# Order of the events of an attention loop, written out by hand as strings

## The chip, the cores and the metric

One core of one Trainium2 chip runs the whole program. The metric is the device time of that core in microseconds (us). Five engines run their own instruction streams in order and meet at semaphores: TensorE (PE, with its weight loads as PEld), VectorE (DVE), ScalarE (ACT), GpSimd (POOL) and SyncE (SP, which here issues most DMAs).

## What is computed

A transformer block: attention with 16 heads of 8 over 4 sequences of 1024 tokens of width 128, rotary embedding and a causal mask, residual and layer norm; then a layer of 8 experts with a gate of which each token uses 2, residual and layer norm.

```python
Q, K, V = (proj(W_Q), proj(W_K), proj(W_V))
Q = _apply_rope(Q, cos, sin)
K = _apply_rope(K, cos, sin)
scores = jnp.einsum('bhsd,bhtd->bhst', Q, K) / jnp.sqrt(jnp.float32(D_K))
scores = jnp.where(causal[None, None], scores, -jnp.inf)
attn = jax.nn.softmax(scores, axis=-1)
out = jnp.einsum('bhst,bhtd->bhsd', attn, V)
...
x = _layernorm(x + _L0_attn_ref(x, ...), axis=-1)
# experts: softmax of the gate, top 2, weights renormalised
h = jax.nn.gelu(jnp.einsum('bsf,efh->bseh', x, W1) + b1)
expert_out = jnp.einsum('bseh,ehf->bsef', h, W2) + b2[None, None]
x = _layernorm(x + jnp.einsum('bsef,bse->bsf', expert_out, selected), axis=-1)
```

## The kernel before

The program has three stages. Up to about 66 us it projects and rotates Q and K and stores them, split in bfloat16 parts, as stacks in HBM. Then comes the attention loop, to about 557 us. Last are the experts: 71 tiles of 128 token-expert pairs, fetched by expert, with a short closing norm.

**Units and steps.** The loop works on 16 units: a batch and a group of 4 heads each, so four units make a batch. A unit has 12 steps; step k is one block of 128 keys against up to 512 queries, and the widths of the steps are 512, 384, 256, 128 for the first half of the queries (steps 0 to 3) and 512 five times, 384, 256, 128 for the second half (steps 4 to 11). What one unit needs:

- **A items**, 40 a unit: PE computes scores of 128 queries once more (L717, with a mask added by L712 and L714 on the diagonal) into one bank of a ring of three PSUM banks; DVE takes the row maximum of that bank (L1217), 256 to 512 columns wide, and frees it. The A items of unit u+1 run during unit u.
- **SPLIT** (POOL, L1448 to L1454) splits the maxima of half a unit into three bfloat16 parts, **MT** (PE, L727) transposes them through the ring, DVE copies them out (L1224), and **MROWS** (SP, L574) writes them by DMA into rows of the query stack, so that the scores come out with the maximum taken off.
- **QK**, two slots a step: PE's scores of two heads (L747) into a bank pair of that slot, then ACT's exponential (L884). The next score in the same slot waits until the exponential before it is done.
- POOL masks the diagonal steps (0 to 3 and 8 to 11) of the exponentials (L1505).
- **PV** (PE, L767), one a step, adds the exponentials times V into one bank; **EV** (ACT, L894) copies that bank out after steps 3 and 11, and **OT** (PE L776, DVE L1230 and L1232) transposes it back through the ring and divides.
- **LOAD** (SP) fetches the stacks of a coming unit, **VX** (POOL) sets up its V.

When a batch's four units are done, a **chain** of 27 links works on it during the next four units: transposes T1 and T2, output projection WO, statistics LNM, variance LNV on POOL, root LNR (DVE, L1038 to L1049), normalising LNA on POOL, the gate LG, its softmax and choice RA to RF, and 16 indirect stores SC (POOL, L1497). T1, WO, T2, LG and RK go through the ring as well. The chain of the last batch follows after the loop, with three events of it ahead in the last unit.

**What sets the order.** `schedule()` writes one list of all events. Every engine walks this one list and issues its own part of each event, in that order, with waits on semaphores. So a place in the list sets the order on each engine, but events that share no engine don't order each other. The events that go through the ring of three banks (A, MT, OT, T1, WO, T2, LG, RK) are numbered in the list's order: writer r waits until DVE has read r-3. Before, the order comes from a rule by steps: two scores of the coming step with the step's share of A items halved between them (`a_quota()` deals the 40 items out by the widths of the steps), then the PV of the step before, then the small events at fixed steps, then one link of the chain.

Of the kernel before, what the change touches and what calls it, by code (L numbers as in the profile page):

```python
# [27 lines left out]
B, S, D = 4, 1024, 128  # L28
# [5 lines left out]
NG = H // GH  # L34
# [64 lines left out]
NU = B * NG  # L99
# [12 lines left out]
AHEAD = {8: "T1", 9: "WO", 10: "LNM"}  # L112
# [4 lines left out]
def a_quota():  # L117

    work = [st[3] for st in B_STEPS]
    return [NA * sum(work[:i + 1]) // sum(work) for i in range(len(work))]  # L120


def schedule():
# [7 lines left out]
    quota = a_quota()  # L131
    ev = []
    ev.append(("VX", 0))
    first = next(k for k in range(NB) if quota[k] >= A_HALF)
# [25 lines left out]

    for u in range(NU):
        for k in range(NB):
            step = u * NB + k
            items = []
            if u + 1 < NU:
                items = [("A", u + 1, n) for n in range(quota[k - 1] if k else 0, quota[k])]
            half = len(items) // 2
            if step + 1 < NU * NB:
                ev.append(("QK", 2 * step + 2))
            ev += items[:half]  # L170
            if step + 1 < NU * NB:
                ev.append(("QK", 2 * step + 3))
            ev += items[half:]
            if u + 1 < NU and k in (first, NB - 1):
                ev.append(("SPLIT", u + 1, int(k == NB - 1)))
            if step:
                ev.append(("PV", step - 1))
                if (step - 1) % NB in C_LAST:
                    ev.append(("EV", 2 * ((step - 1) // NB) + C_LAST.index((step - 1) % NB)))
            for back in (0, 1):  # L180

                if step >= 3 and (step - 3) % NB == C_LAST[back]:
                    ev.append(("OT", 2 * ((step - 3) // NB) + back))
            if k == 2 and u + 2 < NU:
                ev.append(("LOAD", u + 2))
            if k == 5 and u + 1 < NU:
                ev.append(("VX", u + 1))
            if k == first + 1 and u + 1 < NU:
                ev += [("MT", u + 1, 0), ("MROWS", u + 1, 0)]
            if k == 0:  # L190
                ev += [("MT", u, 1), ("MROWS", u, 1)]
            if u >= NG:
                ev += after(u // NG - 1).get(u % NG * NB + k, [])
            if u == NU - 1 and k in AHEAD:
                ev.append((AHEAD[k], B - 1, 0))
# [1396 lines left out]
```

How the kernel before makes its waits and increments, by code:

```python
        @block.sync  # L471
# [8 lines left out]
            def fill_rows(b, n):  # L480
                sp.dma_start(stack_q[b:b + n, :, MROW // 8].rearrange("b c p n -> p (b c) n"),
                             fill[:, 0:1, 0:CH].broadcast_to([P, 2 * n, CH])).then_inc(fills[min(b, 1)], 16)
                sp.dma_start(stack_k[b:b + n, MROW // 8].rearrange("b p n -> p b n"),
                             fill[:, 1:2, :].broadcast_to([P, n, S])).then_inc(fills[min(b, 1)], 16)
            for b in range(1, B):
                sp.dma_start(xT_sb[:, b * S:(b + 1) * S], xT[:, b * S:(b + 1) * S]).then_inc(xT_in[b + 1], 16)
                if b == 1:
                    sp.wait_ge(fill_set, 2)
                    fill_rows(0, 1)
            sp.dma_start(id_sb[:, :], ident).then_inc(loads, 16)
            sp.dma_start(half_f[:, :, :], halves).then_inc(loads, 16)
# [16 lines left out]
                    dst = stack_k[b, zs, :, i * CH:(i + 1) * CH] if w_ else stack_q[b, i, zs]  # L510
                    sp.dma_start(dst.rearrange("z p n -> p z n"),
                                 parts[:, i, part, w_, :].unsqueeze(1).broadcast_to([P, len(blocks), CH])
                                 ).then_inc(stored[i][part], 16)
            sp.wait_ge(stacks_clear, 1)
            def load_unit(b, g):
# [11 lines left out]
            for c in range(NCH + 1):  # L529
                if c < NCH:
                    sp.wait_ge(part_done, first_part(c))
                    store(c, 0)
                if c == 3:
                    sp.wait_ge(fills[0], 16 * 2)
```

## Time and profile before

| | us |
|---|---|
| median of 3 runs | 746.32 |
| lowest, highest | 744.93, 746.68 |
| profiled execution: span from its first to its last instruction | 742.1 |
| in it: the attention loop | some 66 to 557 |
| busy: PE, DVE, ACT, POOL | 650.9, 585.0, 439.6, 340.6 |

The profile is of one execution; what lies around its span isn't shown by it, and the median of the runs is 4.2 us above it. Busy time of PE is modelled for the ends of matmuls. The loop is regular: units with no chain beside them take the same time one after the other, and units with a chain repeat by four.

### The profile page before, as it was taken

To read this page: it belongs to the slowest core of one execution; us is meant where nothing else is said; L and a number is where in the kernel's file an instruction comes from. 1 tells how busy PE (TensorE), PEld (TensorE's weight loads), DVE (VectorE), ACT (ScalarE), POOL (GpSimd) and SP (SyncE) were. 2 spreads that over 40 slices of the span, in tenths; PEclk is the share of its full clock that TensorE was granted. 3 is DMA by queue.
4 is the path that set the end of the run, shared out by engine and by line. 5 is a ranking of instruction groups with operands and counts; after the bars stand their busy time and mean duration, and the time that the engine had idled before them with its cause. 6 is when DMAs were issued, how large, how long until landed. Compare 5 with 4: busy or idle time off the path is not lost.

```text
span 742.1 us, 16777 instructions
## 1 busy us (share of the span) xinstructions
PE 650.9 (88%) x5543; PEld 348.2 (47%) x5543; DVE 585.0 (79%) x1454; ACT 439.6 (59%) x835; POOL 340.6 (46%) x659
## 2 busy tenths in 40 slices
PE   7978999999989999998899999889887888999970
PEld 3444333333434333343333333433226887999970
DVE  8978788888897988888899889899756783455485
ACT  2433666676556567664656765556673655666745
POOL 4962142242162448517145751724670367755540
PEclk9995899999999999999999999999997999999995
DMA  8894329110101012010011211100016668899955
GB/s 290 272 304 164 114 84 245 52 40 14 52 2 51 8 54 84 20 52 23 29 31 37 86 35 29 51 2 3 24 34 182 173 177 236 263 255 265 271 206 170
DMA packets 60037, 83.19 MB, mean 112 GB/s; under 512 B 9250, under 2 KB 38312, under 8 KB 59952
## 3 DMA queue, kind: packets, MB, share of 16 engines
q1 hardware_dynamic: 55632, 73.58, 33.0%
q0 software_dynamic: 4320, 8.53, 3.2%
q8 instruction: 47, 0.77, 0.4%
q14 instruction: 38, 0.31, 0.1%
HBM read 55.37 MB, written 26.77 MB: 111 GB/s over the span
## 4 chain that ended last, share of the span: by engine, by line
PE 53%; DVE 30%; issue 6%; DMA 3%; POOL 2%; ACT 2%; SPq 2%; ACTq 0%; POOLq 0%; DVEq 0%
DVE mx L1217 17%; PE banks L767 15%; PE banks L717 9%; PE banks L747 6%; PE banks L826 5%; PE banks L837 5%; PE banks L776 3%; PE banks L712 2%; PE banks L659 2%; ACT region L884 2%; DMA region<-pairs 1%; PE banks L674 1%; PE banks L806 1%; PE banks L783 1%; PE banks L727 1%
## 5 line engine op out<-in xcount | busy, mean ns | idle before, releaser
L1217 DVE TENSOR_REDUCE mx<-banks 128x1 f32<-128x512 f32 (+3 forms) x640 | 364.7, 631 | 42.4 <-PE banks L717 40.2
L884 ACT ACTIVATE region<-banks 128x1024 f32<-128x1024 f32 (+3 forms) x256 | 201.0, 842 | 132.4 <-PE banks L747 132.3
L717 PE MATMUL banks<-region 64*128 64x512 bf16 (+3 forms) x768 | 185.4, 336 | 12.6 <-DVE mx L1217 10.3
L747 PE MATMUL banks<-region 64*128 64x512 bf16 (+3 forms) x768 | 138.3, 336 | 8.6 <-ACT region L884 5.8
L767 PE MATMUL banks<-region 128*32 128x512 f32 (+3 forms) x1024 | 118.8, 538 | 0.1
L884 ACT ACTIVATE cs_sb<-banks 128x1024 f32<-128x1024 f32 (+2 forms) x128 | 91.7, 758 | 42.6 <-PE banks L747 42.0
L1514 POOL DMA_INDIRECT results<-region,dest x71 | 70.1, 987 | 77.1 <-DVE region L1362 69.8
L712 PE MATMUL banks<-mask_sb,half_sb 64*128 64x128 bf16 (+1 forms) x384 | 81.2, 246 | 22.4 <-DVE mx L1217 18.4
L1505 POOL TENSOR_SCALAR_AFFINE_SELECT region<-region 128x256 f32<-128x256 f32 x160 | 63.7, 406 | 80.0 <-ACT region L884 78.1
L1505 POOL TENSOR_SCALAR_AFFINE_SELECT cs_sb<-cs_sb 128x256 f32<-128x256 f32 x96 | 38.0, 407 | 125.2 <-ACT cs_sb L884 124.3
L747 PEld LDWEIGHTS banks<-region 64*128 64x128 bf16 x768 | 41.9, 94 | 107.5 <-issue 42.3
L717 PEld LDWEIGHTS banks<-region 64*128 64x128 bf16 x768 | 62.0, 97 | 48.2 <-DVE mx L1217 35.5
L826 PE MATMUL banks<-w_sb,region 128*128 x568 | 77.6, 281 | 6.7 <-issue 3.8
L919 ACT ACTIVATE region<-banks,w1e 128x128 f32<-128x128 f32 x284 | 81.4, 376 | 1.4 <-PE banks L837 1.3
L837 PE MATMUL banks<-region,w1e 128*128 128x128 f32 x568 | 77.2, 280 | 0.7 <-ACT region L911 0.7
L826 PEld LDWEIGHTS banks<-w_sb,region 128*128 128x128 f32 x568 | 69.8, 194 | 10.2 <-issue 10.1
L1497 POOL DMA_INDIRECT pairs<-xT_sb,slot x64 | 63.1, 986 | 23.7 <-issue 13.3
L837 PEld LDWEIGHTS banks<-region,w1e 128*128 128x128 f32 x568 | 71.0, 197 | 1.5 <-ACT region L911 1.5
L1362 DVE SCALAR_TENSOR_TENSOR region<-banks,region 128x128 f32<-128x128 f32 x71 | 24.9, 350 | 56.8 <-PE banks L826 56.0
L714 PE MATMUL banks<-mask_sb,half_sb 64*128 64x64 bf16 (+1 forms) x384 | 68.6, 205 | 0.0
L712 PEld LDWEIGHTS banks<-mask_sb,half_sb 64*128 64x128 bf16 x384 | 34.4, 96 | 59.9 <-DVE mx L1217 46.1
L911 ACT COPY region<-banks 128x128 f32<-128x128 f32 x71 | 18.8, 265 | 62.2 <-PE banks L846 61.6
(203 smaller groups left out, 706.8 us busy)
## 6 DMA issues: line engine op xcount, KB each, us to landing
w1e<-in_w SPq DMA_DIRECT2D x71, 322.0 KB
region<-stack_q SPq DMA_DIRECT2D x64, 112.0 KB
region<-stack_k SPq DMA_DIRECT2D x32, 224.0 KB
region<-pairs SPq DMA_DIRECT2D x71, 66.0 KB
stack_q<-x_sb SPq DMA_DIRECT2D x8, 384.0 KB, 3.7
stack_k<-x_sb SPq DMA_DIRECT2D x8, 384.0 KB, 5.0
region<-results SPq DMA_DIRECT2D x6, 512.0 KB, 5.6
stack_q<-x_sb SPq DMA_DIRECT2D x8, 256.0 KB, 3.6
```

Of the source, the lines that this page charges most:

```text
L712: mm(view[:, :, n - P:n], half_sb[rows, 0, :], mask_sb[rows, 0, 0:k, :], start=True, stop=False, skip_group_check=True)
L714: mm(view[:, :, n - P // 2:n], half_sb[rows, 1, :], mask_sb[rows, 1, 0:k, P // 2:P], start=False, stop=False, skip_group_check=True)
L717: last = mm(ring[:, bank, m * n:(m + 1) * n], qst[rows, v % NG, sb_ // 4, slot_, sb_ % 4 * P:(sb_ % 4 + 1) * P], kst[rows, v % NG, slot_, ...
L747: last = mm(score[:, slot_, par, 0:n], kst[rows, u % NG, slot_, j * P:(j + 1) * P], qst[rows, u % NG, c, slot_, s0 - c * CH:s0 - c * CH + ...
L767: last = mm(pv[32 * h:32 * h + 32, s0 - c * CH:s0 - c * CH + n], vx[:, u % NG, j, h, :], probs[(2 * e[1] + slot_) % 6][:, par, 0:n], start ...
L826: last = mm(down[k % 2], hg[:, k % 2, hc * P:(hc + 1) * P], w2_sb[:, bass.ds(e, 1), hc, :].rearrange("p a n -> p (a n)"), start=(hc == 0), ...
L837: last = mm(hidden[k % 2][:, hc * P:(hc + 1) * P], w1e[:, k, hc * P:(hc + 1) * P], xgT[:, k % 2, :], start=(hc == 0), stop=(hc == HC - 1), ...
L884: nc.scalar.activation(probs[i % 6][:, :, 0:n], score[:, i % 2, :, 0:n], ACT.Exp, scale=SCALE).then_inc(exp_done, 1)
L919: nc.scalar.activation(hg[:, k % 2, cols], hidden[k % 2][:, cols], ACT.Gelu_apprx_tanh, bias=w1e[:, k, HID + hc:HID + hc + 1]).then_inc(ge ...
L1217: read(v.tensor_reduce(dst, src, AX.X, ALU.max, negate=True))
L1505: pp.affine_select(out=block_, in_=block_, compare_op=ALU.is_ge, fill=0.0, base=0, pattern=[[0, 2], [1, P]], channel_multiplier=-1).then_i ...
L1514: pp.indirect_dma_start(out=results, out_offset=bass.IndirectOffsetOnAxis(ap=dest[:, k, :], axis=0), in_=ys[:, k, :], in_offset=None, boun ...
```

## The change

The rule by steps goes, with `a_quota()`, and a table of seven strings takes its place: one for the first unit, one for the other units without a chain ("plain"), four for the units with a chain ("after0" to "after3"), and one for the last. Each letter takes the next event of its kind from a list: a is an A item, q a QK, p a PV, e EV, o OT, s SPLIT, m MT, r MROWS, l LOAD, v VX, c the next link of the chain, t the early tile table (TA), and n one of the last batch's events ahead of time. Spaces mean nothing. The order within a kind stays. What the events do, their number, the buffers and all waits are the same. A unit's string need not hold its 40 A items: items move across the joins of units, and the chain's links are no longer one a step.

```diff
-AHEAD = {8: "T1", 9: "WO", 10: "LNM"}
+AHEAD = ("T1", "WO", "LNM")
...
-def a_quota():
-
-    work = [st[3] for st in B_STEPS]
-    return [NA * sum(work[:i + 1]) // sum(work) for i in range(len(work))]
...
+ORDER = {
...
+    "plain": (
+        "a qaaqea qpmaaapaqaa qpaq qaqaap qraqaeapam qaaqapa qsaaqapa qlqaap qavaapqaarap qqaasp "
+        "qaaq qaqapoo "
+    ),
+    "after0": (
+        "aveaaapmaaa qoaqa qapaaaq qpqaaspca qapqaeacr qaaqvca qacaaqopcc qaaqlcap qaqmcp "
+        "qacraqp qaaqp qaacpqa qaapqaa "
+    ),
+    "after1": (
+        "qeapsaaaapaaaamcqrac qaqaap qaqc qaapcaccqca qeamvoacqapac qasrpaaq qaoqccpac qpaqa "
+        "qapqcaaal qpcaq qaaqapa qaappeaqaascaa "
+    ),
...
+    "last": (
+        "p qq qemqc qpcqp qqop qpectqccc qpcqp qccqp qoqr qpq qpqn qqpcppnecon "
+    ),
+}
...
-            if step + 1 < NU * NB:
-                ev.append(("QK", 2 * step + 2))
-            ev += items[:half]
-            if step + 1 < NU * NB:
-                ev.append(("QK", 2 * step + 3))
-            ev += items[half:]
-            if u + 1 < NU and k in (first, NB - 1):
-                ev.append(("SPLIT", u + 1, int(k == NB - 1)))
-            if step:
-                ev.append(("PV", step - 1))
...
+        kind = "last" if u == NU - 1 else f"after{u % NG}" if u >= NG else "plain" if u else "first"
+        for letter in ORDER[kind].replace(" ", ""):
+            if to_come[letter]:
+                ev.append(to_come[letter].pop(0))
+    assert not any(to_come.values())
```

Two places show how instructions move. Line numbers in the new program are 12 higher. The first is PE in the third unit, around the scores of the 128-wide step 3 and of step 4 behind it. L767 is PV, L776 OT, L747 a score, L712, L714 and L717 one masked A item. Before:

```order
L717 MATMUL banks<-region 128x512
L767 MATMUL banks<-region 32x384 x4
L776 MATMUL banks<-id_sb,ot 128x128 x4
L747 MATMUL banks<-region 128x512 x4
L712 MATMUL banks<-mask_sb,half_sb 128x128
L714 MATMUL banks<-mask_sb,half_sb 128x64
L717 MATMUL banks<-region 128x512
L767 MATMUL banks<-cs_sb,region 32x256 x4
```

The same place now:

```order
L779 MATMUL banks<-region 32x384 x4
L724 MATMUL banks<-mask_sb,half_sb 128x128
L726 MATMUL banks<-mask_sb,half_sb 128x64
L729 MATMUL banks<-region 128x512
L759 MATMUL banks<-region 128x128 x2
L759 MATMUL banks<-region 128x512 x2
L724 MATMUL banks<-mask_sb,half_sb 128x128
L726 MATMUL banks<-mask_sb,half_sb 128x64
L729 MATMUL banks<-region 128x512
L759 MATMUL banks<-region 128x512 x2
L729 MATMUL banks<-region 128x512 x2
L779 MATMUL banks<-cs_sb,region 32x256 x4
```

Both scores of step 4 stood side by side with one A item behind them; now one A item stands between them, two behind, and the second score of step 3 has come next to the first of step 4, while OT has moved elsewhere.

The second place is DVE in the fifth unit, at the layer norm's root of the first finished batch (L1302 are its statistics, L1038 to L1049 the root with its Newton steps, L1224 the copy behind MT). Before:

```order
L1302 BN_STATS stats<-y 128x6 x4
L1217 TENSOR_REDUCE mx<-banks 128x1 x5
L1038 TENSOR_SCALAR rstd<-dev 128x8
L1040 TENSOR_SCALAR rstd<-rstd 128x8
L1045 TENSOR_TENSOR nwt<-rstd 128x8
L1047 SCALAR_TENSOR_TENSOR nwt<-nwt,dev 128x8
L1049 SCALAR_TENSOR_TENSOR rstd<-nwt,rstd 128x8
L1217 TENSOR_REDUCE mx<-banks 128x1 x2
L1221 TENSOR_TENSOR mx<-mx 128x4x4
```

Now, ten rows at the same work:

```order
L1314 BN_STATS stats<-y 128x6 x8
L1229 TENSOR_REDUCE mx<-banks 128x1 x4
L1236 COPY mparts<-banks 48x128
L1050 TENSOR_SCALAR rstd<-dev 128x8
L1052 TENSOR_SCALAR rstd<-rstd 128x8
L1057 TENSOR_TENSOR nwt<-rstd 128x8
L1059 SCALAR_TENSOR_TENSOR nwt<-nwt,dev 128x8
L1061 SCALAR_TENSOR_TENSOR rstd<-nwt,rstd 128x8
L1229 TENSOR_REDUCE mx<-banks 128x1
L1057 TENSOR_TENSOR nwt<-rstd 128x8
```

PE's rows that lie beside this root now are a transpose MT, a 512-wide PV, a score and the A items behind it:

```order
L739 MATMUL banks<-idb_sb,msp 96x128
L779 MATMUL banks<-region 32x512 x4
L759 MATMUL banks<-region 128x384 x2
L724 MATMUL banks<-mask_sb,half_sb 128x128
L726 MATMUL banks<-mask_sb,half_sb 128x64
L729 MATMUL banks<-region 128x384
```

The root stood at the end of the unit, with the last reductions of the coming unit's maxima between its two parts; now it stands three steps earlier, the statistics of both halves are in one piece, and one A item is between its parts.

## Rows read from the trace of the kernel before

**Rows 1.** Windows by stage; columns in the first line, counts in brackets.
```profile
core 0: us, PE busy (x) PEld busy (x) DVE busy (x) ACT busy (x) POOL busy (x), PEclk, DMA share, GB/s
81.58:192.10 110.52, 102.74 (x1002) 39.07 (x1003) 97.27 (x189) 75.60 (x105) 33.48 (x100) 1.00 0.31 90
...
204.30:330.54 126.24, 115.07 (x1054) 46.58 (x1052) 110.64 (x246) 77.70 (x107) 60.39 (x145) 0.97 0.12 40
...
456.80:511.50 54.70, 48.50 (x445) 20.51 (x444) 49.26 (x124) 31.21 (x45) 24.96 (x69) 0.97 0.06 19
```

**Rows 2.** Costliest lines, 109 to 136.64: busy, mean ns | idle before, its releaser.
```profile
L1217 DVE TENSOR_REDUCE mx<-banks 128x1 f32<-128x512 f32 (+3 forms) x40 | 22.8, 631 | 2.7 <-PE banks L717 2.7
```

**Rows 3.** Timeline of DVE in units without a chain: start, us, [idle before].
```profile
123.89 3.08 DVE L1217 TENSOR_REDUCE mx<-banks 128x1 f32<-128x512 f32 x5 [0.38 <-PE banks L717]
...
129.60 1.29 DVE L1217 TENSOR_REDUCE mx<-banks 128x2 f32<-128x512 f32 x2 [0.26 <-PE banks L717]
...
132.97 1.75 DVE L1217 TENSOR_REDUCE mx<-banks 128x1 f32<-128x384 f32 x3 [0.27 <-PE banks L717]
...
135.53 0.69 DVE L1217 TENSOR_REDUCE mx<-banks 128x1 f32<-128x512 f32 x1 [0.25 <-PE banks L717]
136.83 0.69 DVE L1217 TENSOR_REDUCE mx<-banks 128x1 f32<-128x512 f32 x1 [0.61 <-PE banks L717]
```

**Rows 4.** Timeline of PE in the same units.
```profile
119.34 1.07 PE L767 MATMUL banks<-region 128*32 128x512 f32 x8
...
130.49 0.23 PE L727 MATMUL banks<-idb_sb,msp 128*96 128x128 bf16 x1 [0.52 <-POOL msp L1454]
...
134.59 0.61 PE L747 MATMUL banks<-region 64*128 64x512 bf16 x4
```

**Rows 5.** Waits of the whole span: who for whom, us in total, times, longest.
```profile
PEld banks L747 <- ACT region L884: 34.8, 57, 0.8
...
PE banks L727 <- POOL msp L1454: 4.9, 9, 0.9
```

**Rows 6.** Timeline of DVE at the root of the first batch.
```profile
216.53 0.16 DVE L1045 TENSOR_TENSOR nwt<-rstd 128x8 f32<-128x8 f32 x1
...
217.57 0.17 DVE L1049 SCALAR_TENSOR_TENSOR rstd<-nwt,rstd 128x8 f32<-128x8 f32 x1
...
223.14 1.75 DVE L1217 TENSOR_REDUCE mx<-banks 128x1 f32<-128x384 f32 x3 [1.39 <-PE banks L717]
```

**Rows 7.** Timeline of PE there.
```profile
215.86 0.28 PE L712 MATMUL banks<-mask_sb,half_sb 64*128 64x256 bf16 x1 [0.61 <-DVE mx L1217]
...
218.25 0.28 PE L712 MATMUL banks<-mask_sb,half_sb 64*128 64x256 bf16 x1 [1.24 <-DVE mx L1217]
```

**Rows 8.** Windows of 1 us there; the granted clock is the column after the engines.
```profile
219.00:220.00 1.00, 1.00 (x18) 0.73 (x11) 0.84 (x3) 0.77 (x2) 1.00 (x2) 0.53 0.00 0
...
223.00:224.00 1.00, 1.00 (x14) 0.31 (x11) 0.86 (x2) 0.58 (x2) 1.00 (x3) 1.00 0.33 109
```

**Rows 9.** Windows of 5 us there.
```profile
220.00:225.00 5.00, 5.00 (x45) 2.09 (x41) 3.34 (x7) 1.68 (x4) 5.00 (x9) 0.75 0.18 53
225.00:230.00 5.00, 4.65 (x48) 2.59 (x46) 3.88 (x9) 4.37 (x5) 1.66 (x5) 1.00 0.38 136
230.00:235.00 5.00, 4.71 (x39) 2.11 (x31) 3.94 (x9) 2.79 (x4) 0.78 (x4) 0.77 0.01 2
235.00:240.00 5.00, 4.81 (x37) 1.83 (x33) 3.66 (x10) 2.39 (x4) 0.00 (x0) 0.89 0.01 2
```

**Rows 10.** Lines by shape, 204.30 to 330.54: the 512-wide exponentials of two heads.
```profile
L884 ACT ACTIVATE region<-banks 128x1024 f32<-128x1024 f32 x32 | 31.1, 1028 | 19.5 <-PE banks L747 19.5
```

**Rows 11.** Timeline of DVE at the end of the loop.
```profile
555.30 0.69 DVE L1287 TENSOR_TENSOR y<-banks,x_sb 128x512 f32<-128x512 f32 x1 [1.72 <-PE banks L806]
556.03 0.88 DVE L1302 BATCH_NORM_STATS2 stats<-y 128x6 f32<-128x128 f32 x4
...
559.08 0.26 DVE L1230 RECIPROCAL rden<-banks 128x16 f32<-128x16 f32 x1 [2.17 <-PE banks L776]
```

More of the change, by code:

```diff
@@ L159, in after @@
         return plan
-    for u in range(NU):
[L162 to L167, printed above, removed]
-            if step + 1 < NU * NB:
-                ev.append(("QK", 2 * step + 2))
-            ev += items[:half]
-            if step + 1 < NU * NB:
-                ev.append(("QK", 2 * step + 3))
-            ev += items[half:]
-            if u + 1 < NU and k in (first, NB - 1):
-                ev.append(("SPLIT", u + 1, int(k == NB - 1)))
-            if step:
-                ev.append(("PV", step - 1))
[L178 to L195, printed above, removed]
-            if u == NU - 1 and k == 4:
-                ev.append(("TA",))
@@ L198, in schedule @@
-    last = NU * NB - 1
-    ev += [("PV", last), ("EV", 2 * NU - 1), ("OT", 2 * NU - 1)]
+    chain = [e for bt in range(B - 1) for _, events in sorted(after(bt).items()) for e in events]
+    to_come = {
+        "a": [("A", u, i) for u in range(1, NU) for i in range(NA)],
+        "q": [("QK", i) for i in range(2, 2 * NU * NB)],
+        "p": [("PV", step) for step in range(NU * NB)],
+        "e": [("EV", n) for n in range(2 * NU)],
+        "o": [("OT", n) for n in range(2 * NU)],
+        "s": [("SPLIT", u, half) for u in range(1, NU) for half in (0, 1)],
+        "m": [("MT", 0, 1)] + [("MT", u, half) for u in range(1, NU) for half in (0, 1)],
+        "r": [("MROWS", 0, 1)] + [("MROWS", u, half) for u in range(1, NU) for half in (0, 1)],
+        "l": [("LOAD", u) for u in range(2, NU)],
+        "v": [("VX", u) for u in range(1, NU)],
+        "c": chain,
+        "n": [(kind, B - 1, 0) for kind in AHEAD],
+        "t": [("TA",)],
+    }
@@ L200, in schedule @@
+    for u in range(NU):
+        kind = "last" if u == NU - 1 else f"after{u % NG}" if u >= NG else "plain" if u else "first"
[3 more added lines that the diff above has]
+    assert not any(to_come.values())
     ev.append(("END",))
-    ahead = [(kind, B - 1, 0) for kind in AHEAD.values()]
+    ahead = [(kind, B - 1, 0) for kind in AHEAD]
     for i, (_, events) in enumerate(sorted(after(B - 1).items())):
```

15 lines of the change are left out of this document (13 added, 2 removed).

## Prediction

> **What bounds the kernel now.** I read the windows by stage first, then the costliest lines of one undisturbed unit, then VectorE's timeline through that unit, and last the places where its idle time is largest. [rows 1] shows three pieces of the attention loop. In the four unit lengths of 27.63 us from 81.58 to 192.10, VectorE (DVE) is busy 97.27 of 110.52 us, which is 88%. In a stretch of four units with the work on a finished batch in it (204.30 to 330.54) it is busy 110.64 of 126.24 us, again 88%. ScalarE (ACT) has 75.60 and 77.70 us of work in the same stretches, so it is no bound as a sum. PE shows 93% and 91%, but the end of a matmul is modelled in these rows, so this isn't all streaming. I take DVE as the engine that sets the loop's pace: what the loop can win is its idle time, and nothing else. That is 13.25 us in the first piece, 15.60 us in the period of four units (the next period, to 456.80, looks the same) and 5.44 us in the last piece.
>
> [rows 2] says what DVE does: one unit has 40 row-maximum reductions (L1217), 22.8 us, and the idle time before them, 2.7 us, ends with PE's score matmul (L717) each time. So DVE isn't late because it has too much to do there; the next bank is not filled yet. A run of five 512-wide reductions takes 3.08 us [rows 3], 0.616 us each, and with three ring banks PE can be at most three reductions, 1.85 us, ahead. Whatever PE does between two writers of the ring for longer than that, waits included, DVE pays.
>
> **The change part by part.** No instruction of the loop is added or taken away: 640 A items, 384 scores (QK), 192 PV steps and the chains of three batches are the same before and after. Only their order on each engine is new, and all of it is priced through DVE's idle time. The counts below are from the order of the events of the units 0 to 14. The two places shown from the order are those of (a), on PE, and of (c), on DVE and PE.
>
> (a) *The hole at the shortest score.* In step 3 of each unit the rule gave one A item, with both scores of the next step side by side ahead of it. The PE row at 134.59 has these four score matmuls in one piece [rows 4], and DVE then idles 0.25 us and 0.61 us, before the reductions at 135.53 and 136.83 [rows 3]: 0.86 us a unit, 15 units, 12.9 us. The new order puts one A item between the two scores of that next step and two behind them. I take half as won, 6.5 us, since the next line makes new pairs; the ends are 0 and 12.9.
>
> (b) *The join of two units.* The transpose MT of the second half of the maxima waits 0.52 us at 130.49 for POOL's split [rows 4], nine such waits make 4.9 us [rows 5], and DVE idles 0.26 us near it, before the reduction at 129.60 [rows 3]. On POOL that split stood behind the masks of step 0, which themselves wait for ACT. In the new order it stands ahead of the masks of step 11 in the plain units and in two of four later ones, and behind those of step 0 as before in the others. 0.26 us times 15 units is 3.9 us; between 0 and 3.9 I take half, 2.
>
> (c) *The root of the layer norm.* The second part of the Newton steps, six small DVE operations from 216.53 to 217.74 [rows 6], came with the ring full and nothing but A items next on PE: PE waited 0.61 and then 1.24 us for DVE [rows 7]. The granted clock then stands at 0.53 in the next window that it shows below 1 and is back at 1.00 four microseconds later [rows 8]; that is the 1.2 GHz level. While it was low DVE idled 1.39 us before the reduction at 223.14 [rows 6]. Over the 20 us from 220 to 240, with a second dip at 230 to 240, DVE is busy 14.82 us [rows 9], where 88% would be 17.6: 2.8 us a batch. The new order moves the root three steps earlier, into steps with 512-wide PV, and puts MT, a PV and two A items beside it on PE. Three batches at 2.8 us are 8.4; between 0 and 8.4 I take 6.
>
> (d) *PV followed by a score.* A 512-wide PV takes PE 1.07 us [rows 4], and the score that follows it keeps the next A item back further; after such places DVE idles 0.27 us (132.97) and 0.38 us (123.89) [rows 3]. This succession, between two writers of the ring, stood 105 times and now stands 72 times, since an A item is put between. 33 fewer at 0.25 us is 8.2 us. The bounds are 0 and 33 times 0.38, 12.5 us; I take 8.
>
> (e) *Scores side by side.* The price is on the other side: two or more scores without a ring writer between them stood 16 times (that of (a), once in each unit) and now 61 times. The second score of a slot must wait until the exponential two scores back has read its bank, 1.03 us for a 512-wide one [rows 10]. If the ring is full that is less than the 1.85 us of cover and costs nothing; at the worst it costs what (a) shows, 0.86 us. I take 0.20 us, nearer to nothing, because (a) is a place where the ring was also fed by one item only. 45 times 0.20 is 9 us lost; the bounds are 0 and 39.
>
> (f) *Long runs.* Between two scores there were never more than three A items; now there are runs of 8 and 9 at six joins. ACT gets no work there for some 5 us. It can afford that, with 35 to 48 us free in the stretches of [rows 1]; I cost it at nothing by that cover. If the cover is gone it turns up in (e). DMA issues (LOAD, MROWS) keep their order on SP but for one unit in four, where a LOAD stands behind the next unit's MROWS and still several steps ahead of its use: nothing.
>
> (g) *The tail.* The ahead-of-time events of the last batch (T1, WO, LNM of its first half) move to the end of the last unit. Before they sat in idle time: DVE idles 1.72 us ahead of the residual add at 555.30 and 2.17 us ahead of OT's reciprocal at 559.08 [rows 11]. Now the first half's WO is issued after the last PV, and LNM (0.88 us [rows 11]) after the last OT. That can delay the last transposes by a part of it: 0 to 1.6 us, I take 0.5. Behind the loop nothing else changes; the expert stage moves with it.
>
> Sum: 6.5 + 2 + 6 + 8 - 9 - 0.5 = 13 us won. The profiled execution spans 742.1 us; the median of the runs, 746.3, is 4.2 us above it, and nothing in the change touches what lies around the span. So about 733 us.
>
> **The rivals.** *Slower: scores side by side starve the ring.* Price (e) at the mean of 0.61 and 0.86, 0.735 us: 33 us lost against 22 won by (a) to (d) less (g), some 757 us. It decides from 22 / 45 = 0.49 us a pair on. For it speaks that PE issues in order, so a score waiting for ACT holds back A items that could go, and that PE's weight loads already wait 34.8 us for the exponentials in the first slot set, 57 times at up to 0.8 us [rows 5]. Against it: ACT has a third of its time free.
>
> *Much faster: the ring never runs dry.* (a) to (d) at their upper ends, 12.9 + 3.9 + 8.4 + 12.5, (e) at 0.1 us, 4.5: 33 us won, 713 us. It would take two thirds of the 50 us idle that [rows 1] and its repeat period hold, which is much for a three-bank ring.
>
> *The clock falls at the long runs.* In a run of 8 or 9 A items PE mostly waits for DVE. Rows show what follows two such waits, 0.61 and 1.24 us: the lower clock level [rows 7, 8], and 1.39 us of DVE idle plus what is around it, 2.8 us with the second dip. With one such dip at each of the six long runs, and at the moved root again, (c) is lost and six times 1.4 us more: 13 - 6 - 8 = -1, about 747. The Trainium skill ("TensorE: Matmul & The Clock Gate", section "HAM oscillation — how this bites in real kernels") says that an engine left idle between groups of matmuls is throttled and pays the warm-up again at every group; the rows at 217 to 223 agree. By that rule the runs would undo the gain.
>
> *It changes nothing*: the idle time only moves within a unit, since DVE's and PE's work are the same; also 746.
>
> **How the numbers follow.** The forecast, won 7 to 20 us, has a chance of 0.42; much faster 0.13; no change, by the clock or by idle time that only moves, 0.19, of which 0.09 is a gain over 0.3%; slower 0.26. What a measurement of this kernel can tell from no change is about 0.3%, 2.2 us. So faster 0.42 + 0.13 + 0.09 = 0.64, same 0.10, slower 0.26. The likeliest time is 733. The range from 713 to 757 reaches to both rivals and leaves out some 0.06 below and 0.13 above.
>
> **What would show it.** DVE's busy share in the loop should rise from 0.88 to about 0.90, units without a chain should take near 26.8 us and the period of four near 122. Step (a) is right if the idle time of 0.61 us after the shortest score is gone, (b) if the wait of L727's successor for POOL is gone, (c) if the granted clock stays at 1.00 around the root. If PE's score matmuls wait more for ACT than before, and DVE's idle time before the reductions has grown, the slower rival is right. If the clock column shows new dips at the unit joins, the third is. If the loop is shorter but the time is not, (g) was priced wrongly.

## The result and the profile after

The changed kernel takes 702.84 us (median of 4 runs, 699.19 to 705.31) against 746.50 us (744.93 to 753.98) of the kernel before: a ratio of 0.940 with an interval of 0.934 to 0.946. That is 43.7 us won, where 13 were forecast, and the time lies below the forecast's range of 713 to 757 us. The profiled execution takes 705.31 us and spans 702.9, 39.2 less than before.

The windows by stage, cut at the ends of units (columns as in [rows 1]: three plain units, the first and the second period of four units, the last two units before the final one):

```profile
100.87:175.68 74.81, 72.37 (x749) 29.14 (x748) 71.17 (x140) 57.18 (x79) 24.91 (x75) 1.00 0.34 95
207.21:321.47 114.26, 110.70 (x1053) 45.64 (x1052) 108.44 (x244) 78.84 (x108) 60.10 (x145) 1.00 0.14 44
321.47:436.55 115.08, 111.74 (x1053) 45.91 (x1052) 108.58 (x245) 78.76 (x108) 60.01 (x145) 0.99 0.13 44
436.55:495.30 58.75, 56.64 (x523) 23.28 (x522) 54.93 (x127) 39.62 (x55) 26.91 (x69) 0.97 0.08 24
```

DVE runs the same instructions, and its share of the loop went from 88% to 94%. The idle time of a period fell from 15.60 to about 6 us. Its busy time fell as well, from 404.25 to 397.01 us over the 15 units named below. That fits fewer and longer runs of reductions: one alone takes 0.69 us and five in a row 3.08 us [rows 3], which is 0.60 us for each that follows another. The length of a unit is read in the DVE timeline as the distance between two rows of the last operation on a unit's maxima (L1221 before, L1233 now). A plain unit takes 25.0 us where it took 27.63, and a period some 115 us (114.26 and 115.08 in the windows above) where it took 126.26. One plain unit before and one now, both with the granted clock at 1.00:

```profile
128.47:156.10 27.63, 25.66 (x254) 9.70 (x250) 24.29 (x48) 18.90 (x27) 8.37 (x25) 1.00 0.12 38
...
125.67:150.67 25.00, 24.37 (x252) 9.85 (x251) 23.82 (x47) 19.02 (x27) 8.30 (x25) 1.00 0.29 86
```

Over the 15 units after the first maxima are done, 461.97 us became 420.64: 41.3 us won, which is all of this execution's gain. What lies ahead of them was 3.2 us longer in this execution, the final unit to the last copy of PV's bank 2.2 us shorter, and the rest 1.1 us longer. Four plain units at 2.63 us less would be 10.5 of the 11 to 12 us that a period won: so the units with a chain won on average about what the plain ones did, and the plain unit is the place to look for the cause. They did not win it evenly: in the second period the unit behind the layer norm's root went from 36.63 to 31.70 us, 4.9 less, and the three others won 1.7 to 2.4 us each.

DVE's timeline in one plain unit now holds three idle stretches, 0.98 us together:

```profile
126.74 2.02 DVE L1229 TENSOR_REDUCE mx<-banks 128x2 f32<-128x256 f32 x4
...
130.74 6.00 DVE L1229 TENSOR_REDUCE mx<-banks 128x1 f32<-128x384 f32 x11 [0.43 <-PE banks L729]
...
136.96 6.17 DVE L1229 TENSOR_REDUCE mx<-banks 128x1 f32<-128x512 f32 x10
143.40 1.49 DVE L1229 TENSOR_REDUCE mx<-banks 128x1 f32<-128x384 f32 x3 [0.27 <-PE banks L729]
145.16 5.47 DVE L1229 TENSOR_REDUCE mx<-banks 128x1 f32<-128x384 f32 x9 [0.28 <-PE banks L729]
```

Runs of mostly two to five reductions [rows 3], with one of nine, have become three runs of nine to eleven and three of three or four. The holes after the shortest score (0.25 and 0.61 us) and at the join (0.26 us) are gone.

The waits of the whole span show that the ring's two sides improved together. Before, the waits between PE's ring writers and DVE's reductions were:

```profile
DVE mx L1217 <- PE banks L717: 40.2, 100, 2.1
...
PE banks L712 <- DVE mx L1217: 18.4, 40, 1.2
...
PE banks L717 <- DVE mx L1217: 10.3, 30, 1.0
```

And now, with two rows that answer to [rows 5]:

```profile
PEld banks L759 <- ACT region L896: 41.0, 63, 0.8
...
DVE mx L1229 <- PE banks L729: 22.7, 46, 2.1
...
PE banks L724 <- DVE mx L1229: 2.6, 10, 0.3
...
PE banks L729 <- DVE mx L1229: 1.6, 5, 0.6
...
PE banks L739 <- POOL msp L1466: 0.5, 1, 0.5
```

Before, each engine waited for the other in turn: DVE 40.2 us for PE's scores, and PE's matmuls 28.7 us for DVE. Now that is 22.7 and 4.2 us. The weight loads of A items wait for DVE as long as they did (L712 and L717 81.6 us, now L724 and L729 82.0 us, in the same view): the ring is still met full, but PE's matmuls no longer stand there. Scores on PE wait somewhat more for ACT (41.0 us from 34.8), and DVE's idle time has not grown from it.

### The profile page after: what moved, and what is told of

Read it like the earlier page. It is cut to its first block, busy times and chain, and to the rows that moved or that the text cites. A ratio compares the mean times of both kernels' runs of the same rounds, so it can differ in the third digit from the quotient of the medians.

```text
span 702.9 us, 16774 instructions
## 1 busy us (share of the span) xinstructions
PE 641.6 (91%) x5543; PEld 350.9 (50%) x5543; DVE 578.1 (82%) x1454; ACT 443.3 (63%) x835; POOL 339.9 (48%) x659
## 4 chain that ended last, share of the span: by engine, by line
PE 56%; DVE 25%; DMA 5%; issue 4%; SPq 4%; POOL 4%; ACT 2%; ACTq 0%; POOLq 0%; DVEq 0%
DVE mx L1229 15%; PE banks L779 14%; PE banks L729 9%; PE banks L759 6%; PE banks L838 5%; PE banks L849 5%; PE banks L671 3%; PE banks L724 3%; DMA region<-pairs 2%; POOL pairs L1509 2%; PE banks L686 2%; PE banks L788 2%; ACT region L896 2%; DMA region<-results 1%; PE banks L795 1%
## 5 line engine op out<-in xcount | busy, mean ns | idle before, releaser
L1229 DVE TENSOR_REDUCE mx<-banks 128x1 f32<-128x512 f32 (+3 forms) x640 | 364.8, 629 | 24.5 <-PE banks L729 22.7
L896 ACT ACTIVATE region<-banks 128x1024 f32<-128x1024 f32 (+3 forms) x256 | 206.3, 839 | 94.2 <-PE banks L759 85.2
L729 PE MATMUL banks<-region 64*128 64x512 bf16 (+3 forms) x768 | 185.4, 336 | 2.7 <-DVE mx L1229 1.6
L759 PE MATMUL banks<-region 64*128 64x512 bf16 (+3 forms) x768 | 154.9, 333 | 6.0 <-ACT region L896 3.0
L779 PE MATMUL banks<-region 128*32 128x512 f32 (+3 forms) x1024 | 115.4, 524 | 0.6 <-ACT ot L906 0.3
L896 ACT ACTIVATE cs_sb<-banks 128x1024 f32<-128x1024 f32 (+2 forms) x128 | 94.3, 761 | 30.8 <-PE banks L759 30.0
L724 PE MATMUL banks<-mask_sb,half_sb 64*128 64x128 bf16 (+1 forms) x384 | 83.8, 246 | 7.9 <-DVE mask_sb L1043 3.4
L759 PEld LDWEIGHTS banks<-region 64*128 64x128 bf16 x768 | 46.2, 94 | 82.7 <-ACT region L896 41.0
L729 PEld LDWEIGHTS banks<-region 64*128 64x128 bf16 x768 | 62.1, 96 | 48.1 <-DVE mx L1229 32.7
L1509 POOL DMA_INDIRECT pairs<-xT_sb,slot x64 | 63.3, 989 | 24.2 <-issue 14.9
L724 PEld LDWEIGHTS banks<-mask_sb,half_sb 64*128 64x128 bf16 x384 | 33.0, 94 | 68.8 <-DVE mx L1229 49.3
```

The lines of the kernel that those rows point to most:

```text
L724: mm(view[:, :, n - P:n], half_sb[rows, 0, :], mask_sb[rows, 0, 0:k, :], start=True, stop=False, skip_group_check=True)
L729: last = mm(ring[:, bank, m * n:(m + 1) * n], qst[rows, v % NG, sb_ // 4, slot_, sb_ % 4 * P:(sb_ % 4 + 1) * P], kst[rows, v % NG, slot_, ...
L759: last = mm(score[:, slot_, par, 0:n], kst[rows, u % NG, slot_, j * P:(j + 1) * P], qst[rows, u % NG, c, slot_, s0 - c * CH:s0 - c * CH + ...
L779: last = mm(pv[32 * h:32 * h + 32, s0 - c * CH:s0 - c * CH + n], vx[:, u % NG, j, h, :], probs[(2 * e[1] + slot_) % 6][:, par, 0:n], start ...
L896: nc.scalar.activation(probs[i % 6][:, :, 0:n], score[:, i % 2, :, 0:n], ACT.Exp, scale=SCALE).then_inc(exp_done, 1)
L1229: read(v.tensor_reduce(dst, src, AX.X, ALU.max, negate=True))
```

## The experiments

Each run's main reading is the length of a plain unit, since units without a chain repeat to within a few hundredths of a microsecond in most orders, as long as the granted clock is 1.00; total times have an interval where they were repeated. The kernel before has 27.63 us, the new one 25.0.

| kernel | plain unit, us | time, us (ratio to before) |
|---|---|---|
| before / after | 27.63 / 25.0 | 746.5 / 702.8 (0.940) |
| PV inside the A items, old rule | 27.68 | 752.5 (1.010, 1.003 to 1.018) |
| scores paired, old rule | 29.75 (31.30 in a unit with the clock at 0.95) | 776.0 (1.041, 1.034 to 1.047) |
| A items dealt evenly, old rule | 26.92 | 735.3 (0.984, 0.974 to 0.993) |
| ring writers inside, old rule | 27.82 | 748.6 (1.005, 1.001 to 1.008) |
| three rules at once | 27.27 | 749.5 (1.005, 1.001 to 1.009) |
| root early, old rule | 27.63 | 752.0 (1.004, 0.999 to 1.009) |
| new deal of A items, PV as the rule | 28.24 (29.41 and 29.82 in units with the clock at 0.94) | 782.2 (1.045, 1.037 to 1.052) |
| new order, PV at step ends in plain | 27.48 | 710.2, one run |
| new order, rule's counts in plain | 26.78 | 706.8, one run |
| new order, chain links spread | 25.0 | 748.7, one run |

**One rule edit at a time.** Four edits of the old rule ask whether a term of the sum holds alone. The first puts PV ahead of the step's last A item:

```diff
-            ev += items[half:]
+            ev += items[half:-1]
+            if step:
+                ev.append(("PV", step - 1))
+            ev += items[half:][-1:]
...
-                ev.append(("PV", step - 1))
```

> The kernel before, its rule by steps kept, with one edit: the PV of a step stands ahead of the last A item of the step instead of behind it, so that an A item and not a score follows each PV on PE. Theory 1 (each place has its own price, as the prediction had it): the 105 places with a PV and then a score go, at 0.25 us each, 26 us won, some 720 us. Theory 2 (the stalls of a step hang together: PE, ACT and DVE are held by one another through the ring and the score banks, and one rule alone only moves the idle time): less than 14 us won, 732 to 746 us, with the idle time before reductions moved to other reductions.

Measured: 752.5 us, 7 more than the runs of the kernel before beside it (745.5). Term (d), PV followed by a score, is worth nothing alone. By the lines view of one plain unit, weight loads for A items, MT and OT waited 6.6 us for DVE's reductions before and 10.2 with this edit: they came to the full ring earlier. The matmuls of A items waited there less (0.8 us before, 0.4 now), and DVE's idle time before its reductions went from 2.7 to 3.4 us.

The second puts both scores of a step side by side everywhere:

```diff
-            ev += items[:half]
             if step + 1 < NU * NB:
                 ev.append(("QK", 2 * step + 3))
-            ev += items[half:]
+            ev += items
```

> The kernel before with one edit: both scores of a step stand side by side and all A items of the step behind them. This makes some 160 new pairs of scores without a ring writer between. Theory 1 (a pair costs what the prediction took, 0.20 us, at the worst 0.86 us): 33 to 140 us lost, 779 us or more. Theory 2 (pairs are covered where A items come behind them): within 10 us of before, 736 to 756 us.

Measured: 776.0 us. 30.5 us more for 164 new pairs (12 in each of 15 units less the 16 there were) is 0.19 us a pair, the price of term (e) in this rhythm; a plain unit at the clock of 1.00, 2.12 us longer with 11 new pairs, gives the same.

The third deals the 40 items evenly over the 12 steps:

```diff
-    return [NA * sum(work[:i + 1]) // sum(work) for i in range(len(work))]
+    return [NA * (i + 1) // NB for i in range(NB)]
```

> The kernel before with one edit: the 40 A items are dealt out evenly, three or four to each step, in place of by the widths of the steps, so that step 3 has three and not one. Theory 1: the hole of 0.86 us a unit behind the shortest step goes, up to 12.9 us won, some 735 us. Theory 2: the wide steps have fewer A items then and ACT sets their pace (2.06 us of exponentials against 3 x 0.616 us of reductions), so the hole is given back there: 744 to 752 us.

Measured: 735.3 us. 15 units took 452.25 us, 9.7 less: the even deal fills the hole at the shortest score (a), whose 0.25 and 0.61 us are gone from DVE's timeline, and it is the only rule edit that won.

The fourth puts the ring's other writers between A items:

```diff
-            ev += items[half:]
+            ev += items[half:half + 1] + inside + items[half + 1:]
```

> The kernel before with one edit: the other writers of the ring (OT, and T1, WO, T2, LG, RK of the chain) stand between the A items of their step instead of behind its PV. In before DVE idled 6.9 us ahead of OT's reciprocals and 5.9 us ahead of the reads of T1, T2 and WO, terms that the sum of the prediction did not have. Theory 1: these 12.8 us are won for the most part, some 736 us. Theory 2: the idle time moves to the reductions behind them: 743 to 748 us.

Measured: 748.6 us. Here `inside` holds OT and the chain's T1, WO, T2, LG and RK. Their idle time only moved. The edit also takes these writers out from between a PV and the next score, a succession that stands 149 times in this order and 105 times in the old one; the two effects are not separated.

**Three of them together.** The first, third and fourth edits in one kernel:

> The kernel before with three rule edits at once: A items dealt evenly over the steps, PV ahead of the last A item of its step, and OT, T1, WO, T2, LG and RK between A items. Alone they gave -12, +6 and +3 us. Theory 1 (each place has its own price, prices add): 735 + 6 + 3 = some 744 us, plain units near 27.2. Theory 2 (they act only together): below 725 us, plain units below 26.3.

Measured: 749.5 us and 27.27 us a plain unit. The prices nearly add (27.63 + 0.05 - 0.71 + 0.19 = 27.16), and theory 2 in this form fell: rules that act together don't give what the strings give. What the strings have beyond them is a place for each single event.

**The root alone.** The first six links share three steps:

```diff
+        if bt < B - 1:
+            order = [order[0] + order[1], order[2] + order[3], order[4] + order[5]] + order[6:9] + [[]] * 3 + order[9:]
```

> The kernel before with one edit: the first six links of a finished batch's chain share three steps, so that the layer norm's root comes three steps earlier, away from the end of the unit, as in the new order; nothing else moves. By step (c) the dip of the granted clock behind the root and 2.8 us of VectorE idle a batch go: period of four units 123.5 us, time 738 us. Rival: the root is late anywhere in the rule's rhythm and the idle only moves: periods within 1 us of 126.25, time within 3 us of before.

Measured: 752.0 us, periods of 127.2 and 128.0. Term (c) fell as a gain of its own, and the trace shows a new wait in its place. Around the moved root (205 to 225 us) the granted clock stays at 1.00. But the transposes T2 now reach PE before POOL has normalised the batch, as PE's timeline shows:

```profile
226.83 0.63 PE L811 MATMUL banks<-id_sb,xT_sb 128*128 128x128 f32 x4 [1.66 <-POOL xT_sb L995]
```

and the clock falls behind that wait (columns as in [rows 1]):

```profile
225.00:230.00 5.00, 2.98 (x26) 1.89 (x22) 2.30 (x5) 3.50 (x5) 2.64 (x7) 0.96 0.37 135
230.00:235.00 5.00, 5.00 (x32) 3.24 (x31) 2.92 (x7) 2.90 (x4) 0.98 (x4) 0.50 0.01 2
235.00:240.00 5.00, 4.81 (x34) 1.40 (x33) 4.18 (x10) 2.30 (x4) 0.00 (x0) 0.85 0.01 2
```

So the dip at 219 us [rows 8] is gone and a longer one has come; the mean clock of that unit is 0.91 in both kernels. That the new wait brings the dip is not shown: the kernel before had its second dip [rows 9] at the same work, with no wait of PE over 0.35 us in the 10 us ahead of it.

**Parts of the strings.** Two halves of what a plain string sets are undone one at a time. First PV goes back behind both scores and all A items of its step, with nothing else moved but EV:

```diff
-        "a qaaqea qpmaaapaqaa qpaq qaqaap qraqaeapam qaaqapa qsaaqapa qlqaap qavaapqaarap qqaasp "
-        "qaaq qaqapoo "
+        "a qaaqape qmaaaaqaap qaqp qaqaap qraqaaapem qaaqaap qsaaqaap qlqaap qavaaqaarap qqaasp qaaqp qaqaoop "
```

> The new order, but in the string of the plain units each PV stands again behind both scores and all A items of its step, as the rule had it; nothing else differs. A PV with a score right behind it then comes 10 times in the plain unit where it comes 5 times in the new one. Theory 1 (each place has its own price, 0.25 us for this one): plain units take 25.0 + 5 x 0.25 = 26.2 us. Theory 2 (places hang together through the ring of three banks; the gain is there only when PV, scores and A items are dealt evenly at once): at least half of the 2.65 us between the old and the new plain unit is lost, 26.3 us or more. If PV's place doesn't matter once the A items are dealt anew: 25.0 us. Units with a chain stay as they are.

Measured: 27.48 us, nearly the old length. Five more places of a PV with a score behind it stand there, and the unit takes 2.48 us more: 0.5 us each, if the loss is shared among them, twice the 0.25 of term (d), with scores and A items in the new order. PE's timeline of this kernel shows one of them:

```profile
144.11 0.39 PE L729 MATMUL banks<-region 64*128 64x512 bf16 x1 [0.36 <-DVE mx L1229]
144.43 1.06 PE L779 MATMUL banks<-cs_sb,region 128*32 128x512 f32 x8
145.43 0.61 PE L759 MATMUL banks<-region 64*128 64x512 bf16 x4
...
146.18 1.06 PE L779 MATMUL banks<-region 128*32 128x512 f32 x8
```

and DVE's shows what follows:

```profile
143.36 2.48 DVE L1229 TENSOR_REDUCE mx<-banks 128x2 f32<-128x512 f32 x4 [0.39 <-PE banks L729]
146.28 1.29 DVE L1229 TENSOR_REDUCE mx<-banks 128x1 f32<-128x512 f32 x2 [0.44 <-PE banks L729]
```

PE first stands 0.36 us before an A item, since the ring is full; the PV behind that item could have run then. Afterwards that PV and four score matmuls come one after the other, DVE empties the ring meanwhile and stands 0.44 us. The new order has an A item between that PV and the scores, and two more between the scores and the next PV. Its PE timeline at the same work:

```profile
139.82 1.06 PE L779 MATMUL banks<-cs_sb,region 128*32 128x512 f32 x8
140.82 0.39 PE L729 MATMUL banks<-region 64*128 64x512 bf16 x1
140.83 0.81 PE L759 MATMUL banks<-region 64*128 64x512 bf16 x4
141.27 0.59 PE L729 MATMUL banks<-region 64*128 64x512 bf16 x2
141.79 1.06 PE L779 MATMUL banks<-region 128*32 128x512 f32 x8
142.78 0.34 PE L759 MATMUL banks<-region 64*128 64x384 bf16 x2
```

There is no wait in these rows, though four score matmuls stand side by side in them.

Then the A items between two scores are counted again as the rule counts them:

```diff
+        "a qaaqeaa qpmapqaa qpaqaa qqap qraaqaepam qaaqaapa qsaaqapa qlaaqaap qavapqaarap qaqaasp qaqa qaqpoo "
```

> The new order, but in the string of the plain units the numbers of A items between two scores are those of the rule (a share by the widths of the step, halved); PV and the ring's other users keep their places as nearly as can be. Scores with no ring writer between them then come once in the plain unit, where they come 4 times in the new one. Theory 1 (each place has its own price): the hole at the shortest score is back, 0.86 us, and three pairs fewer are worth 0.6, so 25.3 us. Theory 2 (dealing of A items and the place of PV act only together): 27 us or more, near the old 27.63.

Measured: 26.78 us, between the two theories: 1.8 us of the 2.63 are lost, with scores side by side once a unit instead of four times.

The other way round, the old rule gets the new counts:

```diff
+DEAL = (2, 1, 4, 2, 1, 0, 1, 2, 1, 3, 2, 2, 2, 2, 0, 2, 3, 3, 0, 2, 2, 0, 1, 2)
...
-    return [NA * sum(work[:i + 1]) // sum(work) for i in range(len(work))]
+    return [sum(DEAL[:2 * i + 2]) for i in range(NB)]
...
-            half = len(items) // 2
+            half = DEAL[2 * k] if items else 0
```

> The kernel before with one edit: the A items of every unit are dealt to the 24 places behind the scores as the new plain string deals them (2,1,4,2,1,0,1,2,1,3,2,2,2,2,0,2,3,3,0,2,2,0,1,2); PV, OT, MT and the chain stay where the rule puts them, at the step's end. Theory 1: the hole at the shortest score goes (0.86 us a unit), three or four more scores without a writer between cost 0.20 us each, so plain units of about 27.5 us and a time within 3 us of before. Theory 2 (deal and PV's place only together): 27.6 or more, no gain. If the deal alone is what matters: near 25.5 us a plain unit, some 35 us less in all.

Measured: 782.2 us, 35 more. A plain unit takes 28.24 us with the granted clock at 1.00, and 29.41 and 29.82 us in two units where it was 0.94; in units with a chain the clock went down to 0.79, so the 35 us are not the price of the counts alone. So the four corners are: old counts with PV at the step's end 27.63, old counts with PV inside 27.68 by the rule and 26.78 in the strings, new counts with PV at the end 27.48 in the strings and 28.24 by the rule, both new 25.0. One half alone wins 0.85 us at most and can lose; the two together win 2.63.

**The chain's links.** In the four strings with a chain the links are spread evenly (c letters moved, as many a string as before):

> The new order, but in the four strings with a chain the links stand at even distances in place of the hand-set places (as many a string as before, the first link where it was). Theory 1 (each place has its own price; links are a few short ring writers): periods of 115 to 117 us. Theory 2 (the chain's links also have to stand where neither VectorE nor the ring is short): 119 us or more, and dips of the granted clock by the root again. Plain units stay at 25.0 us.

Measured: 748.7 us, periods of 129.3 and 138.7; plain units unchanged. The whole gain is lost by moving links alone, so the hand-set places matter there too. Part of the loss is time at a lower clock: the longest unit takes 41.86 us at a mean clock of 0.76, where the new order has 31.70 us at 0.95. One place shows why it can cost that much: PE waits for the rows of the coming maxima,

```profile
300.95 1.03 PE L759 MATMUL banks<-region 64*128 64x512 bf16 x4 [5.04 <-DMA region<-mparts]
```

and the granted clock then stands at the lower level for over ten microseconds:

```profile
299.00:304.00 5.00, 3.05 (x23) 1.17 (x24) 0.87 (x2) 1.94 (x2) 0.33 (x2) 0.50 0.01 2
304.00:309.00 5.00, 5.00 (x41) 2.61 (x37) 3.84 (x9) 1.40 (x2) 1.77 (x7) 0.50 0.02 4
309.00:314.00 5.00, 5.00 (x43) 1.75 (x42) 3.52 (x7) 2.13 (x4) 1.23 (x4) 0.69 0.36 104
```

Which link makes these rows late was not tried, and how the rest of the loss divides among the links is open.

**Which engine's work sets the pace.** The row maxima read half of their columns, on the new order and on the old:

```diff
-... .rearrange("p (k n) -> p k n", k=len(slots))
+... .rearrange("p (k n) -> p k n", k=len(slots))[:, :, 0:n // 2]
```

> The new order, but each row maximum of an A item reads only the first half of its columns (part of the computation is left out), so VectorE has some 9.7 us less work a unit (28 reductions of 512 columns at 0.68 to 0.41 us by the rows of the two widths, 8 of 384 at 0.2 less, 4 of 256 at 0.13 less). If VectorE sets the pace in the new order: plain units fall well below 25.0 us, to 21 to 22, where ScalarE's 19 us and PE's scores are next. If PE, whose rows are 97% busy, sets it: 24 us or more.

> The kernel before, its row maxima reading half of their columns (part of the computation is left out), with some 9.7 us less work of VectorE a unit. If VectorE's work and the waits for it set the pace of the rule too: plain units of 23 to 25 us, from 27.63. If the rule's order of scores, exponentials and PV on PE and ScalarE has a pace of its own: 26 us or more.

Measured: 24.22 us a plain unit on the new order and 25.74 on the old (683.9 and 696.4 us in all). The window of one plain unit of the new order with halved maxima:

```profile
141.76:165.98 24.22, 23.60 (x255) 9.25 (x251) 15.36 (x47) 19.02 (x27) 8.28 (x25) 1.00 0.13 41
```

DVE lost 8.5 us of work (23.82 before the halving), and the unit got 0.8 us shorter. PE, at 23.60 us by rows whose ends are modelled, is the next limit right below DVE. So "DVE sets the pace" was half of it: two engines with almost the same amount of work share a short ring. Of the 2.63 us between the orders 1.5 remain with DVE relieved.

**Whether ACT couples them.** The exponentials take half of their columns from the second unit on:

```diff
+                    n = n if i < 2 * NB else n // 2
                     nc.scalar.activation(probs[i % 6][:, :, 0:n], score[:, i % 2, :, 0:n], ACT.Exp,
```

> The kernel before, its exponentials from the second unit on taking half of their columns (part of the computation is left out), so a 512-wide one takes some 0.6 us in place of 1.03. If the rule's rhythm is held up by scores that wait on PE for ScalarE to free their slot, and A items behind them: plain units of 26 us or less, from 27.63. If it is only the order of PE's own work against VectorE's ring: 27.3 or more.

> The new order with the same halved exponentials (part of the computation is left out). If the new order already hides the scores' waits for ScalarE: plain units within 0.3 us of 25.0. If those waits still cost it something: 24.5 or less.

> The new order with PV at the step's ends in the plain units (27.48 us a unit in their steady part), and halved exponentials (part of the computation is left out). If PV behind the scores hurts since it waits for the exponential of the score just ahead of it or makes the next score late: 26 us or less. If it hurts by its own 1.07 us between two writers of the ring: 27 or more.

> The kernel before with both halved, the row maxima and the exponentials (part of the computation is left out): what PE alone can do in the rule's order. Both waits as causes: 24 us a plain unit or less, below the 25.74 with the maxima halved alone. PE's order alone: 25.5 or more.

Measured: 27.1 us on the old order, 25.01 on the new, 27.48 on the new with PV at the step's ends, and 24.82 on the old with both halved. Scores that wait for ACT cost the old plain unit 0.5 us and the new one nothing; with PV at the ends they are not the cause either.

**Whether it is the ring.** All writers use two banks of the three:

```diff
+USED = 2
...
-                if r is not None and r >= RING:
+                if r is not None and r >= USED:
...
-                    pe.wait_ge(ring_read, r - RING + 1)
-                bank = None if r is None else r % RING
+                    pe.wait_ge(ring_read, r - USED + 1)
+                bank = None if r is None else r % USED
```

> The kernel before with a ring of two banks in place of three for all its writers, nothing else. If the plain unit's idle time comes from stretches of PE work that outlast what the ring holds ahead, a bank less (0.6 us of VectorE's work) lengthens each such stretch: 8 or more of them a unit, so 31 us a plain unit or more, from 27.63. If the third bank hardly matters in the rule's order: 28.2 or less.

> The new order with a ring of two banks. If the new order is good because PE's stretches between two writers of the ring fit into what three banks hold, it loses at least as much as the old one by a bank less: 29 us or more, from 25.0. If its dealing is good for any depth: 26.5 or less, still below the old order with three banks.

Measured: 32.96 us a plain unit on the old order; on the new one 31.61 and 32.20 us with the granted clock at 1.00, and 33.57 in a unit where it was 0.95; 859 and 834 us in all. The third bank is worth 5.3 us to the old order and 6.6 to 7.2 to the new. With two banks 0.8 to 1.4 of the new order's 2.63 us in a plain unit are left, and 25 of some 44 us over the whole run, where single units with a chain had clocks down to 0.74 (old) and 0.80 (new). So a part of the advantage, about half or more in a plain unit, hangs on the third bank.

## Why the prediction was wrong

The sign was right, and so was the place: the gain is for the most part DVE's idle time in the loop, with the experts and the tail as they were. The size was not: 13 us, where 43.7 came, more than the 33 of the rival in which the ring never runs dry.

- **The sum itself failed**: each place with a price of its own, four gains at about half of their bounds, less a loss. The corners above show that the prices belong to an order, not to a place. The upper bounds of (a) to (d) with no loss, 37.7 us, would have come near the 41.3 that the units won, but by luck, as (c), (d) and what was left out show. And "two thirds of the 50 us idle", "much for a three-bank ring", was no bound: with the same three banks DVE's idle time in a plain unit went from 3.34 to 1.18 us.
- **(a) The hole at the shortest score**: gone, as said. Sized 6.5; the even deal alone, which fills it, won 9.7 in the old rule. What it is worth in the new order no run shows.
- **(b) The join**: PE's waits of MT for POOL's split went from 4.9 to 0.5 us, and DVE's 0.26 us with it. No run takes this step alone.
- **(c) The root and the clock**: in the new order the granted clock stays at 1.00 around all three roots, so what was to be seen is there. But the second dip, which the term priced too and the kernel before had in its first two periods, stands in two of the new order's three (rows below). And moving the root early in the old rule wins nothing: PE then waits for POOL, and the clock falls behind that; what was left out is who is late next. What the step was worth in the new order stays open: the unit behind the root won 5.7, 4.9 and 3.4 us in the three periods, but items move across the joins, and a whole period won only 0.7 to 1.5 us beyond four times the plain unit's gain.
- **(d) PV followed by a score**: 8 us were expected. Alone in the old rule it is worth nothing (a plain unit of 27.68 us from 27.63), in the new plain string some 0.5 us a place. Mis-sized in both.
- **(e) Scores side by side**: 0.20 us, and 0.19 in the old rhythm. But it was charged to the new order, where it isn't seen: the 9 us lost did not happen. The row of the new order with four score matmuls in one piece has no wait behind it; no run prices a pair in that order.
- **(f) Long runs**: nothing, as said.
- **(g) The tail**: 0.5 us was charged; from the last copy of PV's bank on ACT to the normalising of the last batch on DVE it took 10.9 us before and 10.6 now. Nothing.
- **Left out of the sum**: the ring's other readers. In the last 14 of the 15 units DVE's idle time before its reductions fell from 30.4 to 11.1 us, and before OT's reciprocal and the copies and adds behind MT, T1, T2 and WO from 17.1 to 2.1; before the gate's scores it rose from 0.4 to 3.0. That is 12 us net that no term had. And DVE's busy time, 7.2 us less, stood at nothing by "its idle time, and nothing else".

Of the rivals, "slower" fell: scores wait more for ACT than before, but DVE's idle time before its reductions fell, and the exponentials at half their columns win the new plain unit nothing. The clock rival also fell in its terms: the granted clock is 1.00 at the joins with the long runs in all three periods. But in the second and third period it falls some 12 us behind such a join, right behind the matmuls of the gate, LG (L795). The second period:

```profile
325.00:330.00 5.00, 4.73 (x43) 2.13 (x41) 4.98 (x10) 2.56 (x5) 2.90 (x7) 1.00 0.02 6
330.00:335.00 5.00, 4.95 (x45) 3.45 (x43) 3.94 (x12) 3.24 (x4) 1.53 (x6) 0.91 0.00 0
335.00:340.00 5.00, 4.90 (x39) 1.56 (x38) 4.14 (x12) 3.44 (x6) 0.00 (x0) 0.75 0.14 43
```

That unit takes 31.70 and 31.80 us in these periods, and 30.87 in the first, at the clock of 1.00. The longest wait of PE's matmuls in the 12 us ahead is 0.34 us, so why the clock falls there stays open. The Trainium skill ("TensorE: Matmul & The Clock Gate", section "HAM oscillation — how this bites in real kernels") says that gaps between groups of matmuls bring the lower clock. The 5.04 us gap in the kernel with spread links agrees, with 0.50 behind it; in the long runs, and ahead of the dips just shown, PE has no gap of that kind.

What the runs show of the cause in a plain unit: scores waiting for ACT are 0.5 of the 2.63 us. The rest is PE's order against the ring: with the same work at the same clock, PV moved back loses 2.48 us and the old counts of A items lose 1.8. How it works is read from the rows of one place: where PE waits for a bank and only then does a PV and scores, PE's wait and DVE's wait add up. Where PV and scores stand at the point at which the ring is full, the wait is filled, and the ring is full again when DVE needs it. That the same holds for the units with a chain is likely, by their gain and by the loss with spread links, but not shown: no run takes it apart there, and the clock has a part in both.

## What to carry to other kernels

When two engines with nearly equal work share a short ring, look at the waits in both directions: where each waits for the other in turn, an order that puts ring-free work at the full ring can win most of the idle time (DVE's went from 57.7 to 23.6 us over the 15 units), while a single edit wins less (10 us at best here) or loses. Price such a reordering as a whole, by the idle time of the busier engine down to what the other engine's work allows (here 27.63 to 24.2 us a unit), not as a sum of places each halved. A price measured in one order (0.19 us a pair) need not hold in another.

## What the runs showed of the hardware that was not expected

- Cutting DVE's work of a plain unit by a third (23.82 to 15.36 us) shortened the new unit by only 0.8 us and the old one by 1.9.
- One bank less in the ring lengthened a plain unit by 5.3 us in the old order and by 6.6 to 7.2 us in the new, far more than the 0.62 us of one reduction.
- After one gap of 5.04 us on PE the granted clock stood at 0.50 in the five microseconds from 304 to 309 with PE busy throughout, and at 0.69 in the five after.
- The same instructions of PE in the same order, in the unit behind the root, ran at a clock of 1.00 in the first period and of 0.95 on average in the second and third, with no wait of PE's matmuls over 0.34 us ahead of the fall.
